# An attention pass with a ring of four gathered groups, two of them in the memory of the node rows, and edge keys compared in the front stages

## The diff under test

The keys of the edges and their comparisons leave the pass. The edges are loaded by ACT in `edge_blocks`, ahead of the node rows; DVE makes the keys there and the comparisons are spread over `edge_blocks` (6, 8 and 4), `att_weights` (3 and 3) and `gat_rows` (three in each of its first five groups, then `addressed`, which now also holds the operations that stood in `gat_finish`). There are 39 of them in place of 47. The stage of `gat_rows` is written out and no longer a loop. The ring of the pass has four buffers; two of them lie in `g.X`, whose first 33 tiles `gat_finish` loads again. The zeroing of the expert slots moves from the first three groups of the pass to groups 25 to 27. POOL issues the first 40 scatters at the end of the pass; `gat_finish` issues 56, `moe0_rows` 96, `moe0_pick` 24, `moe0_bias` 40, `moe0` 344 and `layer_rows` 232.

```diff
-HALO = 48
+HALO = 40
...
-COUNTS = (56, 152, 176, 216, 544)
+COMPARED = (6, 14, 18, 21, 24)
+COUNTS = (40, 96, 192, 216, 256, 600)
 PLACES = 56
 SC = 5
 GB = 16
 GROUPS = C // GB
-RING = 3
+RING = 4
+HELD = 2
 WROW = D + 2 * HEADS
-assert GROUPS * GB == C and GROUPS % RING == 1
+assert GROUPS * GB == C
+XT = HELD * GB * WROW // D
+assert XT * D == HELD * GB * WROW and XT <= NT - 1
...
+            dve.memset(g.ends[0][:, :], PITCH - 1)
...
+            for a, name in zip(g.ends, ("src", "dst")):
+                v = g.inp[name]
+                lines = lambda first, n: v[first:first + n * SC1].rearrange("(p c) -> p c", c=SC1)
+                cells = lambda first, n: v[first:first + n].rearrange("(a c) -> a c", a=1)
+                act.dma_start(a[0:P - 1, HALO:HALO + SC1], lines(0, P - 1)).then_inc(edges_in, 16)
+                act.dma_start(a[P - 1:P, HALO:HALO + TAIL], cells((P - 1) * SC1, TAIL)).then_inc(edges_in, 16)
+                act.dma_start(a[1:P - 1, 0:HALO], lines(SC1 - HALO, P - 2)[:, 0:HALO]).then_inc(edges_in, 16)
+                act.dma_start(a[P - 1:P, 0:HALO], cells((P - 1) * SC1 - HALO, HALO)).then_inc(edges_in, 16)
+                act.dma_start(a[0:P - 2, HALO + SC1:EXT], lines(SC1, P - 2)[:, 0:HALO]).then_inc(edges_in, 16)
+                act.dma_start(a[P - 2:P - 1, HALO + SC1:EXT], cells((P - 1) * SC1, HALO)).then_inc(edges_in, 16)
             x = g.inp["x"]
...
+                keys = EdgeKeys(g, keyed)
+                dve.wait_ge(edges_in, 192)
+                keys.made(dve)
+                keys.compared(dve, 0, COMPARED[0])
...
                 ins.then_inc(ge_ready, 1)
+                    keys.compared(dve, COMPARED[0], COMPARED[1])
                 dve.wait_ge(located, 1)
...
+                    keys.compared(dve, COMPARED[1], COMPARED[2])
                 dve.wait_ge(tile_row, 1)
...
+            keys.compared(dve, COMPARED[2], COMPARED[3])
+            dve.wait_ge(bad_sum, 1)
+            dve.tensor_scalar(g.irregular[:, :], ps[0:1, 6, 0:1], 1.0, None, ALU.min)
+            dve.tensor_scalar(g.limit[:, :], ps[:, 6, 0:1], 1000.0, None, ALU.mult)
             dve.wait_ge(turned, 1)
...
+            keys.compared(dve, COMPARED[3], COMPARED[4])
             dve.wait_ge(product1, 1)
...
+            nc.tensor.matmul(ps[:, 6, 0:1], g.ones[:, :], g.bad[:, :], start=True, stop=True).then_inc(bad_sum, 1)
...
+        def numbers(pool):
+            pool.iota(spare[:, :], [[1, SC1]], base=NP, channel_multiplier=PITCH).then_inc(numbered, 1)
+
+        def keep(dve, rows, i):
+
+            per = -(-(HALO - 1 - COMPARED[4]) // (NG - 1))
+            first = COMPARED[4] + per * i
+            keys.compared(dve, min(first, HALO - 1), min(first + per, HALO - 1))
+            if i == NG - 1:
+                dve.wait_ge(numbered, 1)
+                keys.addressed(dve, spare, again, once)
...
+                  keep=keep, beside=numbers, straight=True)
...
-        rows = sb("rows", [P, RING, GB, WROW])
+        kept_rows = sb("rows", [P, RING - HELD, GB, WROW])
+        held_rows = g.X[:, 0:XT, :].rearrange("p t d -> p (t d)").rearrange("p (z k w) -> p z k w", z=HELD, k=GB)
...
+        def ring(z):
+
+            z = z % RING
+            return held_rows[:, z] if z < HELD else kept_rows[:, z - HELD]
...
-                if n < NT:
-                    sp.dma_start(g.adj[n * P:(n + 1) * P, 0:NP].rearrange("p (a c) -> p a c", c=TG),
+                for t in range(n, min(n + 1, NT)):
+                    sp.dma_start(g.adj[t * P:(t + 1) * P, 0:NP].rearrange("p (a c) -> p a c", c=TG),
                                  zero[:, :].bitcast(U8)[:, None, 0:TG].broadcast_to([P, NG, TG])).then_inc(zeroed, 16)
-                if n < 3:
+                if 25 <= n < 28:
                     q = BLOCKS0 * B0 // 3
-                    sp.dma_start(g.slots0[n * q:(n + 1) * q, :].rearrange("(p t) d -> p t d", p=P),
-                                 zero[:, None, :].broadcast_to([P, q // P, D])).then_inc(zeroed, 16)
-            sp.wait_ge(padded, 2)
-            for a, name in zip(ends, ("src", "dst")):
...
+                    sp.dma_start(g.slots0[(n - 25) * q:(n - 24) * q, :].rearrange("(p t) d -> p t d", p=P),
+                                 zero[:, None, :].broadcast_to([P, q // P, D])).then_inc(slots_zeroed, 16)
...
-                        pool.indirect_dma_start(rows[:, z, k, :], None, g.gtable,
+                        pool.indirect_dma_start(ring(z)[:, k, :], None, g.gtable,
                                                 bass.IndirectOffsetOnAxis(idx[:, z, k:k + 1], 0)).then_inc(landed[z], 16)
             groups(pool, body)
+            pool.wait_ge(zeroed, 16 * NT)
+            count_some(g, pool, 0, COUNTS[0])
...
-                    if sl == 12 and m == 2:
-                        keys()
-                    if 0 < m - 2 < HALO:
-                        if sl == 6:
-                            made.need(made.k)
-                            compared(m - 2)
-                        if sl == 12:
-                            counted(m - 2)
-                    if sl == 12 and m - 2 == HALO:
-                        made.need(made.k)
-                        addressed()
...
+                first, end = G * i, min(G * i + G, XT)
+                if first < end:
+                    sp.dma_start(g.X[:, first:end, :], g.inp["x"][first * P:end * P, :].rearrange("(t p) d -> p t d", p=P)).then_inc(rows_in[i % 2], 16)
...
-            pool.iota(spare[:, :], [[1, SC1]], base=NP, channel_multiplier=PITCH).then_inc(numbered, 1)
-            pool.wait_ge(placed, 1)
-            count_some(g, pool, 0, COUNTS[0])
-
-        @block.tensor
-        def _(pe):
-            nc.tensor.matmul(ps[:, 0, 0:1], g.ones[:, :], g.bad[:, :], start=True, stop=True).then_inc(summed, 1)
+            count_some(g, pool, COUNTS[0], COUNTS[1])
...
-            place = g.place[:, 0:SC1]
...
-            dve.tensor_tensor(place, once[:, :], again[:, :], ALU.bitwise_or).then_inc(placed, 1)
...
+class EdgeKeys:
+    def __init__(self, g, sem):
+        self.g, self.sem, self.n = g, sem, 0
+        self.key = g.place[:, :].bitcast(F32)
+        self.ahead, self.behind = (g.ends[1][:, :].bitcast(BF16)[:, k * SC1:(k + 1) * SC1] for k in range(2))
+    def link(self, dve, ins):
+        self.n += 1
+        ins.then_inc(self.sem, 1)
+        dve.wait_ge(self.sem, self.n)
+    def made(self, dve):
+        g, key, ends, same = self.g, self.key, self.g.ends, self.g.same
+        mine = slice(HALO, HALO + SC1)
+        go = lambda ins: self.link(dve, ins)
+        go(dve.memset(key[:, 0:1], 0.0))
+        go(dve.tensor_tensor(key[:, 1:EXT], ends[1][:, 1:EXT], ends[1][:, 0:EXT - 1], ALU.not_equal))
+        go(dve.tensor_tensor_scan(key, key, key, 0.0, ALU.add, ALU.max))
+        go(dve.scalar_tensor_tensor(key, key, float(PITCH), ends[0][:, :], ALU.mult, ALU.add))
+        go(dve.tensor_tensor(same[:, 0:SC1], ends[1][:, mine], ends[1][:, 2 * HALO:EXT], ALU.is_equal))
+        go(dve.tensor_reduce(g.bad[:, :], same[:, 0:SC1], AX.X, ALU.add))
+        go(dve.tensor_scalar(ends[1][:, :], ends[1][:, :], 13, None, ALU.logical_shift_left))
+        go(dve.tensor_tensor(ends[0][:, :], ends[0][:, :], ends[1][:, :], ALU.bitwise_or))
+        dve.memset(self.ahead, 0.0)
+        go(dve.memset(self.behind, 0.0))
+    def compared(self, dve, first, end):
+        g, same = self.g, self.g.same
+        for k in range(first + 1, end + 1):
+            self.link(dve, dve.tensor_tensor(same[:, :], self.key[:, 0:HALO + SC1], self.key[:, k:HALO + SC1 + k], ALU.is_equal))
+            dve.tensor_tensor(self.ahead, self.ahead, same[:, HALO:HALO + SC1], ALU.add)
+            self.link(dve, dve.tensor_tensor(self.behind, self.behind, same[:, HALO - k:HALO - k + SC1], ALU.add))
+    def addressed(self, dve, spare, again, once):
+        g, place = self.g, self.g.ends[0][:, HALO:HALO + SC1]
+        go = lambda ins: self.link(dve, ins)
+        go(dve.tensor_scalar(g.same[:, 0:SC1], self.behind, 0.0, None, ALU.is_le))
+        go(dve.scalar_tensor_tensor(g.value[:, :], self.ahead, 1.0, g.same[:, 0:SC1], ALU.add, ALU.mult))
+        dve.tensor_scalar(again[:, :], g.value[:, :], g.limit[:, 0:1], -1.0, ALU.is_le, ALU.mult)
+        go(dve.tensor_scalar(once[:, :], g.value[:, :], g.limit[:, 0:1], -1.0, ALU.is_gt, ALU.mult))
+        dve.tensor_tensor(again[:, :], again[:, :], spare[:, :], ALU.bitwise_and)
+        go(dve.tensor_tensor(once[:, :], once[:, :], place, ALU.bitwise_and))
+        dve.tensor_tensor(g.place[:, 0:SC1], once[:, :], again[:, :], ALU.bitwise_or)
...
-            count_some(g, pool, COUNTS[4], SC1)
+            count_some(g, pool, COUNTS[5], SC1)
...
```

More of the change, by code:

```diff
@@ L254, in _ @@
                 ins.then_inc(ge_ready, 1)
+                if not again:
+                    keys.compared(dve, COMPARED[0], COMPARED[1])
                 dve.wait_ge(located, 1)
@@ L501, in __init__, with repeat @@
         nload = len(weights) + (bias is not None) + len(extra)
```

(34 more changed lines are left out.)

101 lines of the change are left out of this document (30 added, 71 removed).

## What the kernel has to compute

```python
# attention: 4 heads of 64 columns, over the edges src -> dst
h = (layernorm(x) @ W).reshape(N, H, C)
e = leaky_relu(a_src[src] + a_dst[dst])
p = exp(e - segment_max(e, dst)[dst])
out = segment_sum(p / segment_sum(p, dst)[dst] * h[src], dst)
x = x + relu(out + bias)
...
# graph network: three times the mean over the edges
agg = segment_sum(h[src], dst) / deg
h = relu(agg @ W_agg[l] + h @ W_self[l] + b_hid[l])
```

## Baseline

| what | value |
|---|---|
| median of 3 runs | 6032.4 us (6026.71 to 6033.19) |
| profiled execution, its own time | 6027.57 us |
| its span, first to last instruction | 6026.0 us |
| PE busy | 4242.6 us (70%) |
| DVE busy | 2770.6 us (46%) |
| POOL busy | 2287.1 us (38%) |
| ACT busy | 1981.1 us (33%) |
| the attention pass | 196.4 to 1741.9 us |
| scatter of the counts (L1292) | 1748.1 to 3196.2 us, in seven stages |

### Profiler output for the unedited kernel

How to read it: one execution, slowest core, us unless ns; L and a number is a source line. 1 busy time by engine, 2 the same in 40 slices (tenths; PEclk the granted TensorE clock), 3 DMA queues, 4 the chain that set the end, 5 groups by cost and what they waited for, 6 DMA issues and landing times. The chain is left out here.

```text
span 6026.0 us, 70000 instructions
## 1 busy us (share of the span) xinstructions
PE 4242.6 (70%) x18152; PEld 3136.8 (52%) x18152; DVE 2770.6 (46%) x7322; ACT 1981.1 (33%) x5006; POOL 2287.1 (38%) x2356
## 2 busy tenths in 40 slices
PE   4376776766632049972307999999999997629992
PEld 3244444444422038861105777677777886616651
DVE  2488888878886211114305777533332332610104
ACT  1244444444532013320004666433333332211112
POOL 0366666666647767767772000100010010030004
PEclk8657656666665559986758999999999998769996
DMA  2643434343320137752102333533335332121213
GB/s 86 199 123 109 114 107 114 111 112 109 86 63 0 56 113 210 211 172 80 31 0 72 102 101 99 182 101 101 100 111 169 96 98 70 46 85 56 74 44 92
DMA packets 618026, 603.74 MB, mean 100 GB/s; under 512 B 151544, under 2 KB 541081, under 8 KB 617651
## 3 DMA queue, kind: packets, MB, share of 16 engines
q1 hardware_dynamic: 501064, 333.49, 18.6%
q0 software_dynamic: 110320, 259.57, 14.7%
q10 hardware_dynamic: 6268, 6.40, 0.3%
HBM read 428.62 MB, written 171.37 MB: 100 GB/s over the span
## 5 line engine op out<-in xcount | busy, mean ns | idle before, releaser
L1932 PE MATMUL gl_ps<-hp,gl_wide 128*128 128x512 f32 x7203 | 1735.8, 398 | 300.1 <-ACT gl_wide L1991 293.0
L1932 PEld LDWEIGHTS gl_ps<-hp,gl_wide 128*128 128x128 f32 x7203 | 1345.9, 188 | 633.1 <-ACT gl_wide L1991 297.3
L1024 PE MATMUL gs_ps<-gs_rows,gs_ohf 128*128 128x260 f32 x1760 | 878.7, 626 | 394.2 <-DVE gs_rows L1177 352.7
L911 POOL DMA_INDIRECT gs_rows<-gtable,gs_idx x880 | 918.1, 1043 | 572.6 <-PE gs_ps L1024 294.4
L1991 ACT CAST gl_wide<-gl_adj 128x512 fp32r<-128x512 uint8 (+2 forms) x1274 | 757.4, 596 | 1075.7 <-PE gl_ps L1932 711.6
L1292 POOL DMA_INDIRECT adj<-value,place x832 | 856.1, 1029 | 310.3 <-issue 268.8
L1024 PEld LDWEIGHTS gs_ps<-gs_rows,gs_ohf 128*128 128x128 f32 x1760 | 447.0, 295 | 509.7 <-issue 436.6
L1991 DVE CAST gl_wide<-gl_adj 128x512 fp32r<-128x512 uint8 (+2 forms) x637 | 262.2, 412 | 721.6 <-PE gl_ps L1932 668.9
L1894 POOL DMA_DIRECT2D parts<-gl_parts x98 | 56.9, 581 | 1224.0 <-DVE gl_parts L2071 1213.4
L961 ACT ACTIVATE gs_rows<-gs_rows 128x64 f32<-128x64 f32 x1760 | 488.2, 338 | 0.0
L2037 DVE TENSOR_TENSOR gl_cs<-gl_cs,gl_adj 128x512 f32<-128x512 f32 (+2 forms) x624 | 411.8, 660 | 60.9 <-DMA gl_adj<-adj 5.1
(11 more groups left out here) (379 smaller groups left out, 5209.1 us busy)
## 6 DMA issues: line engine op xcount, KB each, us to landing
gl_adj<-adj SPq DMA_DIRECT2D x1617, 64.0 KB, 1.9
m_w<-in_L_ffn_W SPq DMA_DIRECT2D x114, 512.0 KB, 5.1
adj<-gs_zero SPq DMA_DIRECT2D x49, 784.0 KB, 4.4
parts<-gl_parts POOLq DMA_DIRECT2D x98, 384.0 KB, 3.0
hp<-parts POOLq DMA_DIRECT2D x14, 1792.0 KB, 10.1
gl_own<-parts POOLq DMA_DIRECT2D x147, 128.0 KB, 3.6
n_w<-in_L_ffn_w SPq DMA_DIRECT2D x16, 1024.0 KB, 11.8
slots<-gs_zero SPq DMA_DIRECT2D x3, 4864.0 KB, 19.1
```

The source lines that it names most:

```text
L911: pool.indirect_dma_start(rows[:, z, k, :], None, g.gtable, bass.IndirectOffsetOnAxis(idx[:, z, k:k + 1], 0)).then_inc(landed[z], 16)
L1024: nc.tensor.matmul(ps[:, sl % U, 0:D + HEADS], ohf[:, (sl // U) % 2, sl % U, :], slot_row(z, sl)[:, 0:D + HEADS], start=True, stop=True).t ...
L1932: ins = nc.tensor.matmul(ps[:, bank(n, u), :], wide[:, (NT * n + j) % WR, u * P:(u + 1) * P], hp[:, j, :], start=j == 0, stop=j == NT - 1)
```

## A guess before measuring

DVE was taken to set the pass's step. The terms, +33 + 0.8 + 11.4 - 37.5 - 109 - 4.4 - 71.4 = -177 us, took 6027.57 to 5850, with a range of 5805 to 5905.

## Measured

Change in run time: -2.5%.

The changed kernel takes 5879.78 us (median of 4, 5877.39 to 5882.97); the kernel before took 6032.8 beside it (6026.71 to 6037.62). The ratio is 0.975, 95% interval 0.9737 to 0.9762. The forecast was 5850 with a range of 5805 to 5905: the gain is 153 us where 183 were forecast. By profiled executions it is 6027.57 - 5882.97 = 144.6 us where the sum said 177.

A forecast was written before the change was run, and what follows sets the result against it.

The forecast's parts named there:

- layer_rows: Stage behind the pass where POOL works alone: 56 fewer scatters at 1.275 us, all counting, -71.4 us.
- the finish stage: gat_finish, bound by POOL's 56 scatters: the 4.4 us of waiting for the places go, -4.4 us.
- the tail scatters: End of the pass: 40 scatters cost POOL 55 us, within 78 us of room, so 0.
- The warning: End of the pass: if the DVE/GpSimd port lock cost as much again, 40 scatters' 82 us would pass the room by 4.
- Edge loads: edge_blocks: two 127-row key loads go over one DMA engine, landing at 42 us (39 to 52); +33 us.
- R1: Rival in edge_blocks: edge loads arrive by the time DVE wants them, the +33 nearly goes, 5817 us; chance 12%.
- Comparisons in the front: Stages ahead of the pass: comparisons go into DVE's waits, 0; gat_rows' period becomes 12.8 us, +11.4 us.
- Start of the pass: First scans on DVE: gathers become the limit, the third scan comes at 266.4 in place of 303.93, -37.5 us.
- Steps: Steps of the pass: DVE sets them; without comparisons they fall from 26.96 to 24.69 us, 48 x 2.27 = -109 us.
- The ring: Steps of the pass: a fourth buffer lets POOL run further ahead, costed at nothing since DVE sets the step.
- The zeroing of the slots: Groups 25 to 27 of the pass: three transfers of about 15.8 us of full DMA engines, taken as 0.
- R3: Rival in mid-pass: zeroing the slots stalls the gathers, up to +47 us, 5897 us; chance 10%.

The follow-up runs named there:

- counts: Changed kernel with scatters dealt out as in the kernel before (none at the pass's end, 328 in moe0, 288 in layer_rows): 5955.0 us.
- run 1484: Not a follow-up run: the words are part of "scatters could run 1484 ns each", a mean time per scatter beside a working DVE.
- all_of_it: Changed kernel with edge key loads cut, slots zeroed from main memory, two adj strips zeroed per group, 54 scatters moved from layer_rows into the pass: 5773.0 us.
- spread: Changed kernel with each of the two 127-row edge key loads cut into 112 and 15 rows: 5840.6 us.
- double: Changed kernel with a comparison and two additions on unused data added on DVE in 47 steps, the comparison behind the gs_arg operations: 5914.3 us.
- before_behind: Kernel before with each step's comparison moved behind the operations on gs_arg: 5967.3 us, ratio to the kernel before 0.9895.
- ring3: Changed kernel with three ring buffers in place of four: 5884.0 us.

## Afterwards

### Why the prediction was right, and where it was off

*The range and the side held.* Four fifths of the forecast gain came (144.6 of 177). Every term that the sum priced came with its sign; of those set at nothing one cost 16 us.

*`layer_rows`, the finish stage, the tail scatters: right.* -71.9 and -5.6 were measured against -71 and -4; `counts` gives the price of the 56 scatters again, 75. The warning that scatters could run 1484 ns each beside a working DVE didn't decide: the 40 end 22 us early, and 54 more fit between gathers at 1005 ns each (`all_of_it`). The 82 us of that warning went by 2.06 us a scatter, for which it names no row; the earlier trace rows give 1.78, or 71 us, and measured were 53 (1599.76 to 1652.7).

*Edge loads: right mechanism, a size off.* One engine carries the two loads, as the 0.74 of an engine had said; `spread` shows it by taking it away. The arrival was 49.5, between the 42 chosen and the bound of 52: the 189 ns from packet to packet would have been a nearer price than the busy time of 139 ns. Other transfers ran at that time, the block copies and from 35 us on the node rows; that they took their share of this engine is inferred. That term was 41 in place of 33 (DVE's copies of `eb_dst` begin at 72.2, before at 31.6). R1, that the load is hidden anyway, was wrong for this shape, and is what happens with the other: 39 us.

*Comparisons in the front: right.* 17.6 and 8.8 us went into DVE's waits and lengthened the chain by 0.2 and 1.0 us; the row stage's period became 12.96 where 12.8 was forecast.

*Start of the pass: right.* The first scan came 275.00 - 252.10 = 22.9 us behind the first gather (24 forecast), and steps 1 to 3 took 66.2 us.

*Steps: the size nearly right, the reason half wrong.* The step, outside the four long ones, fell from 26.96 to 24.87 where 24.69 was forecast. The size was read from steps that ran without a comparison, and so it didn't hang on the reason. But "DVE sets the step, and the comparison's 2.23 us are what it costs" was not the mechanism: `double` put the same work back for 0.8 us a step, and by the earlier trace rows DVE was idle for (1267.30 - 1029.74)/47 = 5.1 us of each step. 1.2 of the 2.1 us came from the comparison's place ahead of `gs_arg`, for which ACT and then PE and DVE itself wait: `before_behind` takes 25.76 us over the same steps 4 to 50. The row that could have told was in the earlier trace rows: the wait of 1.17 us for PE right behind the comparison, which the prediction called short.

*The ring at nothing: right*, shown by `ring3`.

*The zeroing of the slots at nothing: this term failed, by 16 us.* The rival R3 had the place and the sign and up to 47 us, but not the mechanism. The gathers had the room that was worked out: ACT's copies wait for a gather only in steps 1 to 3. It was DVE that stalled, in its register loads, 4.1 us a step.
